# A two-layer graph network over a binary adjacency: the first pass over the matrix with unrolled rows, interleaved blocks and another split of the side work

**Profiler page.** One profiled execution on the slowest core, in us unless ns is written; L12 is line 12 of the kernel. 1 busy time (PEld: TensorE's weight loads), 2 busy tenths in 40 slices (PEclk: granted clock), 3 DMA queues, 4 the chain that ended last, 5 costly groups with the idle time before them and its releaser, 6 DMA issues.

```text
span 1378.5 us, 27255 instructions
## 1 busy us (share of the span) xinstructions
PE 1215.5 (88%) x9450; PEld 816.5 (59%) x9450; DVE 1044.5 (76%) x2699; ACT 874.2 (63%) x1255; POOL 207.7 (15%) x166
## 2 busy tenths in 40 slices
PE   2688979978979998997999999799999999899886
PEld 1344635644645654654645645587777878777675
DVE  4978888877887888877787796886655555788996
ACT  3577767665676666666666665376455555777784
POOL 6600020020020010020020030232200000121221
PEclk9899999999999999999999999899999999999998
DMA  8799999898898899898888793000000000000000
GB/s 263 278 376 385 334 336 368 317 341 305 323 341 324 322 333 363 318 329 307 302 323 326 282 324 138 1 0 1 0 1 0 1 0 1 1 8 9 16 16 17
DMA packets 91442, 276.74 MB, mean 201 GB/s; under 512 B 24240, under 2 KB 25776, under 8 KB 91312
## 3 DMA queue, kind: packets, MB, share of 16 engines
q1 hardware_dynamic: 88336, 273.17, 54.6%
q10 hardware_dynamic: 2976, 1.87, 0.6%
HBM read 272.92 MB, written 2.10 MB: 200 GB/s over the span
## 4 chain that ended last, share of the span: by engine, by line
issue 43%; PE 38%; DVE 8%; POOL 7%; DMA 2%; ACT 1%; POOLq 0%; DVEq 0%; ACTq 0%; SPq 0%
PE acc L882 20%; PE acc L690 10%; POOL root L560 3%; PE ps_pack L681 2%; PE ps_pack L844 2%; PE ps_pack L842 2%; PE ps_epi L718 1%; DMA zpart<-in_x 1%; DVE wide L1181 1%; DVE marks L951 1%; DVE planes L969 1%; DVE twos L1167 1%; POOL feats L554 1%; PE ps_epi L857 1%; POOL agg L549 1%
## 5 line engine op out<-in xcount | busy, mean ns | idle before, releaser
L453 ACT ACTIVATE raw<-raw 128x1024 f32<-128x1024 uint32 x512 | 535.3, 1046 | 270.9 <-DVE marks L951 270.7
L690 PE MATMUL acc<-planes,feats 128*128 128x512 fp8e4 x2512 | 578.9, 387 | 1.7 <-DVE planes L969 1.7
L690 PEld LDWEIGHTS acc<-planes,feats 128*128 128x128 bf16 x2512 | 241.4, 99 | 280.2 <-issue 22.7
L476 ACT ACTIVATE wide<-twos 128x2048 fp32r<-128x2048 fp8e4 x150 | 284.1, 1916 | 167.5 <-PE acc L882 124.9
L951 DVE TENSOR_SCALAR marks<-raw 128x2048 uint8<-128x2048 f32 x256 | 318.0, 1262 | 42.1 <-DMA raw<-in_adj 35.7
L1181 DVE TENSOR_SCALAR wide<-twos 128x2048 fp32r<-128x2048 uint8 x150 | 185.1, 1234 | 73.5 <-PE acc L882 72.4
L681 PE MATMUL ps_pack<-pow,marks 128*128 128x64 bf16 x4096 | 146.4, 196 | 93.2 <-DVE marks L951 81.1
L681 PEld LDWEIGHTS ps_pack<-pow,marks 128*128 128x128 fp8e4 x4096 | 138.9, 100 | 125.5 <-issue 113.6
L969 DVE TENSOR_SCALAR planes<-packed 128x128 uint32<-128x128 uint32 (+1 forms) x1024 | 182.1, 252 | 23.2 <-DVE packed L956 22.8
L560 POOL TENSOR_TENSOR root<-stat,minus_half 128x8 f32<-128x8 f32 (+1 forms) x26 | 51.4, 2006 | 818.0 <-DVE stat L1054 626.6
L1167 DVE TENSOR_SCALAR twos<-packed 128x128 uint32<-128x128 uint32 x600 | 124.8, 271 | 52.4 <-ACT wide L476 45.9
(11 more groups left out here) (133 smaller groups left out, 848.2 us busy)
## 6 DMA issues: line engine op xcount, KB each, us to landing
raw<-in_adj SPq DMA_DIRECT2D x256, 1024.0 KB, 6.3
src<-in_x SPq DMA_DIRECT2D x8, 256.0 KB, 7.4
out<-result SPq DMA_DIRECT2D x8, 256.0 KB, 2.6
zpart<-in_x SPq DMA_DIRECT2D x1, 512.0 KB, 4.7
w_own<-in_L_gnn_W ACTq DMA_DIRECT2D x8, 16.0 KB, 6.8
w_a<-in_L_gnn_W ACTq DMA_DIRECT2D x4, 16.0 KB, 8.4
w_y<-in_L_gnn_W ACTq DMA_DIRECT2D x2, 16.0 KB, 7.0
w_x<-in_L_gnn_W ACTq DMA_DIRECT2D x2, 16.0 KB, 6.0
```

The costliest lines, as they stand in the source:

```text
L453: ins = act.activation(words, words.bitcast(U32), ACT.Sign, accum_out=nonzero[:, bass.ds(J * TB + (2 * u + q), 1), I])
L476: act.activation(out_ap, twos[:, u % 2].bitcast(F8), ACT.Abs).then_inc(low_ready, 1)
L690: mm = pe.matmul(acc[g][:, h, :], feats[g][:, I * TB + a, :], planes[:, h, a, :], start=(start or g in opens) and a == 0, stop=a == TB - 1 ...
```

**Timings so far.**

| what | value |
| --- | --- |
| time, median of 3 runs (lowest to highest) | 1381.94 us (1377.43 to 1383.08) |
| the profiled execution's own time | 1380.26 us |
| its span in the profile | 1378.5 us |
| mean granted TensorE clock | 0.97 of full speed |
| TensorE matmul busy (PE) | 1215.5 us, 88% |
| VectorE busy (DVE) | 1044.5 us, 76% |
| ScalarE busy (ACT) | 874.2 us, 63% |
| GpSimd busy (POOL) | 207.7 us, 15% |
| stage 1 products (L690), first start to last start | 29.5 to 858.1 us |
| moved by the load queue q1 | 273.17 MB |
| highest rate in one of the page's 40 slices | 385 GB/s |

**Reference program.**

```python
def layer0(X, adj, W, b):
    deg = clip(sum(adj, axis=1) + 1.0, 1.0, None)
    h = (adj @ X + X) / deg
    out = relu(concatenate([X, h], axis=1) @ W + b)
    return out / maximum(norm(out, axis=1), 1e-12)

def layer1(x, adj, W):                 # two hops
    for k in range(2):
        x = tanh(concatenate([adj @ x, x], axis=1) @ W[k])
    return x

x = layernorm(x + layer0(x, adj, W0, b0))
x = layernorm(x + layer1(x, adj, W1))
```

**Modification.**

- The hardware loops over rows and the run-time test `If(J > I)` on TensorE are gone from stage 1; every row is unrolled and has a column order of its own, heavy and light blocks in turn where it can.
- The epilogue's weighing goes one tile a step in steps 0 to 7, where it went two tiles a step in four steps.
- VectorE makes the bf16 splits of `x` and of the new features, and the pairs `y_high`; GpSimd made them. GpSimd takes over two small scalings of the statistics (`normal`, and `deviation`, its like for the layer norm).
- ScalarE copies the sums and the turned features from PSUM; VectorE did.
- The row's own features are turned from `zpart`, all four pairs at once at step 12, so the reload of `x` into `src` is gone; the adjacency is loaded ahead of most of `x` and of the weights.

```diff
-ORDER_FIRST = [7, 6, 5, 4, 3, 2, 1, 0]
-ORDER_LOW = [7, 6, 5, 4, 3, 0, 1, 2]
-ORDER_HIGH = [7, 6, 0, 1, 2, 3, 4, 5]
-ORDER_LAST = [7, 0, 1, 2, 3, 4, 5, 6]
+ORDERS = [[7, 6, 5, 4, 3, 2, 1, 0], [7, 6, 5, 4, 3, 2, 1, 0], [7, 6, 0, 5, 4, 3, 2, 1], [7, 6, 0, 5, 4, 1, 3, 2],
+          [7, 0, 6, 1, 5, 2, 4, 3], [7, 0, 1, 6, 2, 3, 5, 4], [7, 0, 1, 2, 6, 3, 4, 5], [7, 0, 1, 2, 3, 4, 5, 6]]
...
+                for k, I in enumerate(ORDERS[J]):
+                    for u in range(4):
+                        if J + k > 0:
+                            sp.wait_ge(counted, 4 * (J * NB + k) + (u - 3))
+                        sp.dma_start(raw[:, u, :].rearrange("p (q c) -> p q c", q=2),
+                                     adj_t[J, I, :, 2 * u:2 * u + 2, :]).then_inc(raw_landed[u], 16)
...
+            def count_step(J, s):
+                k, h = divmod(s, 2)
+                for u in (2 * h, 2 * h + 1):
+                    act.wait_ge(marked, J * 4 * NB + (4 * k + u + 1))
+                    for q in range(2):
+                        words = raw[:, u, q * BLK:(q + 1) * BLK]
+                        tile, I = J * TB + (2 * u + q), ORDERS[J][k]
+                        ins = act.activation(words, words.bitcast(U32), ACT.Sign,
+                                             accum_out=nonzero[:, tile:tile + 1, I])
+                    ins.then_inc(counted, 1)
+            def save_acc(J, h):
+                act.wait_ge(product_done, J * STEPS + STEPS - 1 + h)
+                if h == 0 and J > 0:
+                    act.wait_ge(x1_ready, J)
+                    act.wait_ge(epi_drained, USES_1 * J)
+                for g in range(GROUPS):
+                    ins = act.activation(agg[g][:, h * HALF:(h + 1) * HALF], acc[g][:, h, :], ACT.Copy, scale=0.5)
+                ins.then_inc(acc_saved, 1)
+            def save_own(J):
+                act.wait_ge(epi_filled, USES_1 * J + 1)
+                act.activation(featT[:, :], ps_epi[:, :], ACT.Copy).then_inc(epi_drained, 1)
+            for J in range(NB):
+                for s in range(STEPS):
+                    count_step(J, s)
+                    if J > 0 and s < 2:
+                        save_acc(J - 1, s)
+                    if s == STEPS - 1:
+                        save_own(J)
...
+            def normal(n, cols=slice(0, TB)):
+                pool.wait_ge(stat_ready, n)
+                pool.tensor_scalar(stat[:, cols], stat[:, cols], L2_EPS ** 2, None, ALU.max).then_inc(pool_step, 1)
+                pool.wait_ge(pool_step, n)
+                pool.tensor_tensor(root[:, cols], stat[:, cols], minus_half[:, cols], ALU.pow).then_inc(root_ready, 1)
...
-            def turn(half, bank):
+            def turn(J):
                 pe.wait_ge(consts, CONSTS)
-                pass_wait(pe)
-                for t in range(2):
-                    pair = 2 * half + t
-                    mm = pe.transpose(bank[:, t * P:(t + 1) * P], src[:, pair * P:(pair + 1) * P],
+                pe.wait_ge(xin_landed[J], 16)
+                if J > 0:
+                    pe.wait_ge(epi_drained, USES_1 * J)
+                for pair in range(4):
+                    mm = pe.transpose(ps_epi[:, pair * P:(pair + 1) * P], zpart[:, J, pair * P:(pair + 1) * P],
...
+            def weigh_tile(J, t):
+                pe.wait_ge(acc_saved, 2 * J + 1 + t // 4)
+                pe.wait_ge(epi_drained, USES_1 * J + 1 + t)
+                weigh(ps_epi, t, 1, ONE, 3 * D)
...
-                    least, most = rows
-                    if first and k == opening:
+                    if J == 0:
+                        if s == 0:
+                            pe.wait_ge(lo_zeroed, 1)
+                        pe.wait_ge(x_ready, k + 1)
                         pe.wait_ge(consts, CONSTS)
                         groups = range(3)
-                    elif first or most <= I:
-                        groups = range(2)
-                    elif I < least:
+                    elif I < J:
                         pe.wait_ge(x1_ready, I + 1)
                         groups = range(3)
                     multiply(I, h, groups, k == 0, opens=[2] if k == opening else []).then_inc(product_done, 1)
-                    piece = s + (1 if slow else 2)
-                    if not first and s > 0 and piece < 6:
-                        epilogue_one(J - 1, piece)
-                    if s == STEPS - 1 and not last:
-                        epilogue_one(J, 0)
-                    if s == STEPS - 2 and last:
-                        epilogue_one(J, 0)
-                        pe.wait_ge(pack_saved, ALL)
-                        turn(1, ps_pack)
-                    if not first and s == 0:
-                        epilogue_one(J - 1, 1)
+                    if J > 0 and s < TB:
+                        weigh_tile(J - 1, s)
+                    if s == TURN_STEP:
+                        turn(J)
...
-            def save_acc(h, groups):
-                for g in groups:
-                    ins = dve.tensor_scalar(agg[g][:, h * HALF:(h + 1) * HALF], acc[g][:, h, :], 0.5, None, ALU.mult)
-                if 2 in groups:
-                    ins.then_inc(acc_saved, 1)
...
+            def split_three(J, whole, col, low_col, n, done):
+                hi, mid, low = (part(J, c) for c in (col, col + D, low_col))
+                dve.tensor_copy(hi, tiles(whole)).then_inc(split, 1)
+                dve.wait_ge(split, 3 * n + 1)
+                dve.tensor_tensor(tiles(rest), tiles(whole), hi, ALU.subtract).then_inc(split, 1)
+                dve.wait_ge(split, 3 * n + 2)
+                dve.tensor_copy(mid, tiles(rest)).then_inc(split, 1)
+                dve.wait_ge(split, 3 * n + 3)
+                dve.tensor_tensor(low, tiles(rest), mid, ALU.subtract).then_inc(done, 1)
+            def split_x(k):
+                I = ORDERS[0][k]
+                dve.wait_ge(xin_landed[I], 16)
+                split_three(I, zpart[:, I, :], XHI, XLO, k, x_ready)
...
+            def keep_own(J):
+                dve.tensor_copy(src[:, :], zpart[:, J, :]).then_inc(src_kept, 1)
+                dve.wait_ge(src_kept, J + 1)
+            def drain(J, first, count, use, bank=ps_epi):
+                dve.wait_ge(epi_filled, use)
+                ps = bank[:, 0:3 * D * count].rearrange("p (t c) -> p t c", t=count)
+                cols = slice(first * D, (first + count) * D)
+                for n in range(count):
+                    t = first + n
+                    dve.scalar_tensor_tensor(z[:, t * D:(t + 1) * D], ps[:, n, D:2 * D], rdeg[:, t:t + 1],
+                                             bias[:, :], ALU.mult, ALU.add).then_inc(biased, 1)
                 dve.tensor_copy(tiles(zpart[:, J, cols]), ps[:, :, 2 * D:3 * D])
-                c.step(dve.tensor_tensor(tiles(z[:, cols]), ps[:, :, D:2 * D],
-                                         rdeg[:, 2 * pair:2 * pair + 2].unsqueeze(2).to_broadcast([P, 2, D]),
-                                         ALU.mult))
-                c.wait()
-                dve.tensor_tensor(tiles(z[:, cols]), tiles(z[:, cols]), ps[:, :, 0:D],
-                                  ALU.add).then_inc(epi_drained, 1)
+                dve.wait_ge(biased, J * TB + first + count)
+                dve.tensor_tensor(tiles(z[:, cols]), tiles(z[:, cols]), ps[:, :, 0:D], ALU.add).then_inc(epi_drained, 1)
...
+            FINISH = {8: (1, 2), 9: (3, 4), 10: (5, 6), 11: (7, 8), 12: (9,)}
...
+                    n = J * STEPS + s
+                    if n + 2 < ALL:
+                        mark(J, s + 2, 0)
+                    if J > 0 and 1 <= s <= TB:
+                        drain(J - 1, s - 1, 1, USES_1 * (J - 1) + 1 + s)
+                    if n + 1 < ALL:
+                        over = s + 1 == STEPS
+                        nxt = ORDERS[J + 1][0] if over else order[(s + 1) // 2]
+                        save_pack(J + 1, 0, nxt) if over else save_pack(J, s + 1, nxt)
+                        dve.wait_ge(pack_saved, n + 2)
+                        expand(J + 1 if over else J, nxt, (s + 1) % 2, n if n > 0 else None)
+                    if n + 2 < ALL:
+                        mark(J, s + 2, 1)
+                    if J == 0 and s % 2 and s < STEPS - 1:
+                        split_x((s + 1) // 2)
+                    if J > 0:
+                        if s == 0:
+                            degrees(J - 1)
+                            keep_own(J - 1)
+                        for m in FINISH.get(s, ()):
+                            finish_one(J - 1, m)
+                        if s == 12:
+                            dve.wait_ge(y_ready, J)
+                            split_three(J - 1, z[:, :], YHI, YLO, NB + J - 1, x1_ready)
+                            if J > 4:
+                                keep_y(J - 1)
```

More of the change, by code:

```diff
@@ L152 @@
 HIGH_PARTS = 0xFFFFF000
-USES_1 = 6
+USES_1 = 1 + TB
+EPI_END = USES_1 * (NB - 1) + 1 + TB // 2
+TURN_STEP = 12
 LN_EPS = 1e-5
@@ L272, in gnn_kernel @@
         acc_saved = sem("acc_saved")
```

(120 more changed lines are left out.)

209 lines of the change are left out of this document (61 added, 148 removed).

**Forecast.** Stage 1 was taken as bound by loads and TensorE in turn, losing time where one hides behind the other. Gains of 7 x 5.5 = 38, 5, 7 and 10 us made 60; two thirds, 40 us, gave 1342 us, 1306 to 1374.

**Effect.** Change in run time: -4.3%.

| what | before | after |
| --- | --- | --- |
| time, median of 4 runs each | 1382.51 us | 1324.58 us |
| ratio, 95% interval | | 0.9574 (0.9545 to 0.9602) |
| the profiled execution's own time, and its span | 1380.26, 1378.5 us | 1325.1, 1323.3 us |
| stage 1 products, first start to last start | 29.5 to 858.1 us | 22.3 to 795.4 us |

The change gains 58 us. All of it lies in stage 1: its last product starts 62.7 us earlier, and the rest of the kernel is a few microseconds longer, 520 us before and 528 us after, in code that the change hardly touches. No run isolates those microseconds: in the traces of all eleven kernels of this document that part takes 520 to 529 us.

The account below looks back on a forecast made before the run.

Parts of the forecast that it names:

- Faster, 1342 us, 1306 to 1374: Whole kernel: predicted to end faster, at 1342 us within 1306 to 1374, chance 0.84.
- two limits take turns: Stage 1, 858 of 1378 us: rows with few heavy blocks go at the loads' pace, the last row at TensorE's.
- Interleaving heavy and light blocks gains up to 10 us: Stage 1 column orders: four buffers hold one block, so 1 us a heavy block at best, some 10 us over 28.
- Spreading the weighing gives 3 us a row, some 20 us in all: Stage 1 epilogue steps: spreading the weighing removes about half of their loss, 4 x 0.7 = 3 us a row.
- The copies at the turn give 2 to 3 us a row: Turn of a row: TensorE stops while VectorE copies sums, 3.6 us a row, of which 2 to 3 are counted.
- Start 7 us, reload of x 5 us: Start: perhaps 7 us, as the first product waits until 29.5 us; removing the reloads of x, 2 MB: 5 us.
- The new passes on VectorE lie mostly in slack: VectorE's splits: four added passes for each split, near 2.5 us a row, mostly in slack.
- Two thirds of 60 us: Discount on the summed gain: 40 of 60 us taken, since VectorE, busy 84 of 100 us, will hold up some steps.
- Stage 2 is untouched: Stage 2, outside stage 1's 858 of 1378 us: claimed to be untouched by the change.
- The way to a slower end, 3 us lost in each row: VectorE's queue has splits and norms ahead of marks, ScalarE's copies delay load buffers: 3 us lost a row, 1400 us; slower 0.09.

**Why the prediction was nearly right in time and wrong in its terms.**

The 58 us come from several parts. The largest single one that was isolated, 20 us (give or take 7), is the place of one instruction: the last scaling of the norm in VectorE's queue, where VectorE waited for GpSimd's root in every row. A chain of kernels from before to after, each ratio to the kernel before:

| kernel | ratio | step |
| --- | --- | --- |
| before | 1 | |
| loops unrolled | 0.9939 | -8 us |
| and the norm's last scaling one step later in VectorE's queue | 0.9796 | -20 us |
| the changed start, norm, weighing code and reload, light blocks first; splits, copies and two tiles weighed a step as before | 0.9615 | -25 us |
| and splits on VectorE | 0.9544 | -10 us |
| and sums copied by ScalarE, one tile weighed a step | 0.9452 | -13 us |
| and the interleaved orders: the changed kernel | 0.9574 | +17 us |

The steps have intervals of 3 us (the first) and of 7 to 9 us (the others). The step of 25 us holds several parts at once, and with them a change of order: light blocks come first more strictly there than in the kernel before, in rows 2, 4 and 5.

- **Faster, 1342 us, 1306 to 1374.** Measured: 1324.58 us for 1382.51 before, 17 below the forecast and inside the range. That the range held owes much to luck: misses of some 20 us stand on both sides of the sum. That two limits take turns, loads in the early rows and TensorE in the late ones, held: after the change the DMA share is 1.00 from 140 to 240 us, and TensorE is busy 103 of 105 us from 655 to 760 us.
- **Interleaving heavy and light blocks gains up to 10 us.** This step failed, in its sign as far as it was tried. It counted how far four buffers can level out heavy and light blocks (with three groups of products and with two), and left out that the weighing lies in a row's first eight steps. With light blocks there, the changed kernel took 1310.9 us, ratio 0.9452 to the kernel before, where the interleaved orders have 0.9574: they cost 17 us (give or take 7). In rows 3 and 6, where the light-first order is exactly that of the kernel before, the traces show 2.5 and 1.6 us of it; in rows 2, 4 and 5 the exact orders of before weren't tried. A heavy step with weighing takes 7.0 us, a light one 5.3, a heavy one without weighing 6.1, and the loads need 5.5 to 5.7 (an estimate, from 2.1 MB a step at 385 and 370 GB/s): it is the weighing that levels the light steps, and heavy blocks belong behind it.
- **Spreading the weighing gives 3 us a row, some 20 us in all.** Failed. With two tiles a step put back the kernel took 1327.2 us, 0.0019 in ratio above the change: 3 us in all (give or take 6), not told apart from it. The steps around, which have no weighing then, take 4.5 us for 5.3, and the buffers carry it over that distance. The prediction priced the long steps and not the short ones that come with them.
- **The copies at the turn give 2 to 3 us a row.** Right in kind, 1.6 us a row in size (give or take 1): with them back on VectorE the kernel took 1338.5 us, ratio 0.9653 for 0.9574. The 3.6 us a row that it started from were misread: the 25.5 us are 39 copies, and a row has six, so they are 4.1 us a row.
- **Start 7 us, reload of x 5 us.** The first product starts 7.2 us earlier and the first row ends 14.7 us earlier. How much of the second comes from the first isn't shown: with the splits on GpSimd in the changed kernel the first product starts 6.8 us later, and the first row ends only 2.9 us later. What was missed: ScalarE, which gives the load buffers back, was kept by issuing loads, nearly all of them of the weights, until its first count at 24.1 us (12.95 after). With all of those loads first again, x split into single loads, the kernel took 1342.1 us, 16 us more by the ratios (0.9691 for 0.9574), and one early step 23 us. The reload by itself wasn't tried.
- **The new passes on VectorE lie mostly in slack.** It held in the timed runs on the changed kernel: with the splits back on GpSimd it took 1328.6 us, ratio 0.9568 for 0.9574. With light blocks first and with copies and weighing as before they gain 10 us (give or take 9) by their place on VectorE: 1320.8 us for 1331.1. A split on GpSimd isn't free for VectorE: the eight expansions beside it took 3.4 us for 1.2. The Trainium skill has a reason, in "SBUF — State Buffer", section "SBUF: two separate sides": the two engines share a pair of ports, and whichever starts first holds them for its whole instruction while the other stands, if VectorE's instruction is one that uses that pair (one in a 2-port mode, or, against a GpSimd instruction that reads SBUF, one with two inputs from there). The trace of the kernel with unrolled loops agrees: of the eight expansions the longest took 1.17 us and the median 0.215, beside GpSimd passes of 1.16, 0.62 and 1.18 us. In which mode they ran no run shows.
- **Loops were given nothing.** They cost 8 us (give or take 3): the kernel before with only its loops unrolled took 1376.4 us, ratio 0.9939. The trace of before had shown it, 3.40 us of VectorE and 2.77 of TensorE with no releaser at one turn.
- **The norm's chain was not in the sum at all.** In the kernel before, the last scaling stood right behind the last statistics, and VectorE waited 1.75 us a row for GpSimd's root (12.3 us in its table of waits). The change puts one step between them. That alone, on the unrolled kernel, gave 20 us (1358.4 us, ratio 0.9796 for 0.9939), give or take 7, where seven waits are 12. The wait and an expansion slowed by GpSimd's split (3.42 us for 1.18) fell into the same step; TensorE stood 4.45 us, and over 20 us around it the loads ran at 325 GB/s for 380. The reverse, this one instruction put back in the changed kernel, wasn't run.
- **Two thirds of 60 us.** The discount, for VectorE holding up some steps, took 20 us off a sum that would have been 2 us from the measured 58. That nearness is luck: the sum had 10 us for an order that cost 17, and some 20 for a weighing that gave 3, and it left out 28 us of the loops and of the norm's chain.
- **Stage 2 is untouched.** The part behind the last product took 528 us for 520. The kernels of all runs lie between 520 and 529 there, and what moves it stays open.
- **The way to a slower end, 3 us lost in each row.** It didn't come: by the traces every row is shorter after the change, by 1.7 us or more.

Open: of the 25 us of the changed start, the shorter norm chain, the reload and the stricter order, 9 to 12 are seen at the start (the first row ends at 118.3 us there, at 127.7 in the unrolled kernel and at 130.7 in that with the late scaling); the rest wasn't split up.

**What to carry to other kernels.**

A wait inside the queue of an engine that feeds everything can cost more than its own length (20 us here for 12 of waiting): look in the table of waits for small ones that come once a row, and put a step of other work between the request and the use. Before interleaving heavy and light work, add up per step everything that rides on it, side work too; what counts is that each step stays near the pace of the loads. An engine that returns buffers shouldn't issue a row of loads first.

**What the runs showed of the hardware that was not expected.**

- VectorE's eight expansions took 1.18 us alone and 3.42 us beside three passes of GpSimd. At the start of the changed kernel a fill by GpSimd runs from 4.74 to 11.66 us, and VectorE's first two marks, 1.22 us each elsewhere, take 7.86 us together, the first of them 6.64:

```profile
4.74 6.92 POOL L563 MEMSET feats<- 128x8192 bf16 x1
6.28 7.86 DVE L911 TENSOR_SCALAR marks<-raw 128x2048 uint8<-128x2048 f32 x2 [3.28 <-DMA raw<-in_adj]
...
12.95 1.06 ACT L440 ACTIVATE raw<-raw 128x1024 f32<-128x1024 uint32 x1 [10.42 <-DVE marks L911]
```

  The first count waits for the first mark, so that mark ended near 12.95 us, 1.3 us after the fill. That the fill may go elsewhere wasn't tried.
- Issuing loads takes an engine's own time, and a row of them more than the single one: six loads of x, issued first of all, held ScalarE's queue for 18.49 us. The first took 0.51 us, as the single one of the changed kernel does (0.48), the fifth 9.44; the 17 small loads of weights behind them took about 0.62 each.
- A back edge of a loop left VectorE idle for 3.40 us and TensorE for 2.77.
